# Vision tower kernel: GpSimd's elementwise work in the attention given to VectorE and ScalarE, k's block form made head by head, scales in one operation fewer

## Chip, cores and metric

The kernel runs on 1 core of one Trainium2 chip. The time is that of the device, in microseconds (us), from one launch; lower is better. The core has five engines with a program of their own each: PE (TensorE, matmuls and transposes), DVE (VectorE), ACT (ScalarE), POOL (GpSimd) and SP (SyncE, which only issues transfers here). They wait for each other by semaphores alone.

## What is computed

Sixteen images of 3x96x96 are cut into 36 patches each (576 tokens of 192 channels), and go through one layer: an attention whose every tensor is rounded to 8 bits with a scale taken from its own largest absolute value, and a mixture of 128 experts with 6 of them for a token.

```python
def fake_quant(x, bits=8):
    qmax = 127
    scale = jnp.maximum(jnp.max(jnp.abs(x)), 1e-08) / qmax
    return jnp.clip(jnp.round(x / scale), -qmax, qmax) * scale

h = tokens(x)                                  # patch convolution + positions
# attention, 12 heads of 16 channels, 36 tokens of an image see each other
qkv = layernorm(h) @ fake_quant(w_in).T
q, k, v = (fake_quant(t) for t in heads_of(qkv))
scores = fake_quant(q @ k.T / sqrt(16))
attn = fake_quant(softmax(scores))
ctx = fake_quant(attn @ v)
r = fake_quant(ctx @ fake_quant(w_out).T) + fake_quant(layernorm(h))
h = h + fake_quant((r - mean) / sqrt(var + 1e-05))   # mean, var over all tokens
h = h + moe(layernorm(h))                      # 128 experts, 6 for a token, and a shared one
```

Each `fake_quant` needs one number from a whole tensor before anything of it can be rounded. So the attention is a chain of global maxima, each of which must be known before the next stage begins.

## The kernel before

The whole kernel is written engine by engine, in the order in which each engine runs; there is no scheduler and no pool of buffers. One block of code for each engine holds all its instructions, and explicit semaphores order them between engines. SP's and POOL's transfers in the attention are few: SP has loaded the patches and shared weights before, and waits for the router's tables; POOL issues three zero fills behind its last maximum.

**A global maximum.** DVE reduces a tensor along the free axis into a column of `am` (semaphore `amax`); POOL reduces the column over the partitions (`all_max(first)`, L477, PARTITION_ALL_REDUCE into `gm`, semaphore `gmax`); DVE makes the scale and its inverse of it (`scale`, L1242 to L1251, four dependent instructions on one number, each linked to the next by a semaphore) and tells ACT (`scaled`). There are eleven of them (`all_max` of columns 0, 1, 2, 3 and 4 together, 5 to 10). In the attention they are: q and k (columns 3, 4), v (5), the scores (6), the attention weights (7), the context (8), the output (9), the normalised sum (10).

**q, k, v.** q, k and v lie as 96 partitions (six heads) x 2 halves (`c` or `kc`) x 576 tokens. ACT adds MAGIC (the rounding constant) after scaling (L653), DVE subtracts it. k is written in a block form: `k_blk` holds, for each image, six copies of the 36 keys, and in copy `h` all rows but those of head `h` are zero, so that one matmul of an image gives the scores of six heads. Before, it is one DVE multiplication by a 0/1 mask for each half (L1326, 3456 elements in a partition). v is treated alike with three copies (`v_rep`): ACT rounds it to bf16 (L666), POOL multiplies it by a mask (L489), PE turns it (L906), and ACT copies it to `v_blk` (L681).

**Scores.** The 16 images are 8 pairs; a pair `p` has one tile of 128 partitions (two images of 64 rows) x 432 (12 heads x 36 keys), `s[:, p, :]`. Row maxima are taken by DVE (L1350), the maximum is subtracted by DVE for pairs 0 to 4 (L1370, `DVE_DIFFS = 5`) and by POOL for pairs 5 to 7 (L498), ACT takes the exponential (L677), DVE sums (L1373) and takes the reciprocal (L1376). Then `all_max(7)`.

**Weights.** Each pair is multiplied by its rows' factors, by DVE for pairs 0 to 4 (L1384) and by POOL for pairs 5 to 7 (L503, `POOL_PAIRS = 3`), and rounded by DVE into `a_q` (L1395). PE turns it (L916), ACT copies (`aT`, L685), PE multiplies by `v_blk` (L925), and DVE takes the context's maxima (L1401). Then `all_max(8)`, the context's scale (L1405 behind it makes the next unit, `Y_U`), ACT's rounding (L694), turning, the output product, `all_max(9)`, the batch norm with `all_max(10)`, the second layer norm, the router and the shared expert (from about 134 us), and a loop over pairs of experts.

Of the kernel before, what the change touches and what calls it, by code (L numbers as in the profile page):

```python
# [133 lines left out]
def vit_tower(nc, patches, conv_w, conv_b, pos_table, w_in, w_out, w_gate, e_bias,  # L134
# [7 lines left out]
    with ExitStack() as ctx:  # L142
# [28 lines left out]
        sc = keep("sc", [128, 40])  # L171
# [11 lines left out]
        with ExitStack() as part:  # L183
# [14 lines left out]
            v_q = attn("v_q", [HALF, 2, TOKENS], BF16)  # L198
# [10 lines left out]
            headk_b = attn("headk_b", [HALF, HEADS_HALF * SEQ], BF16)  # L209
            headv_b = attn("headv_b", [HALF, REP * SEQ], BF16)  # L210
# [14 lines left out]
        def moe(name, shape, dt=F32):  # L225
# [46 lines left out]
         A_S, A_I, C_U, C_S, C_I, Y_U, Y_S, Y_I, R_S, R_I, T0) = range(26)  # L272

# [17 lines left out]
        v_scaled, v_shift, v_rounded = sem("v_scaled"), sem("v_shift"), sem("v_rounded")  # L291
# [3 lines left out]
        s_diff_by_pool = sem("s_diff_by_pool")  # L295
        a_scaled, factor_ready, a_by_pool = sem("a_scaled"), sem("factor_ready"), sem("a_by_pool")
# [164 lines left out]
        def _(pool):  # L461
# [23 lines left out]
            pool.wait_ge(consts_b, 4)  # L485

            for kc in range(2):
                pool.wait_ge(v_rounded, kc + 1)
                pool.tensor_tensor(v_rep[:, kc, :, :].rearrange("p b (a k) -> p b a k", a=REP),  # L489
                                   v_q[:, kc, :].rearrange("p (b k) -> p b k", b=IMAGES).unsqueeze(2).to_broadcast([HALF, IMAGES, REP, SEQ]),  # L490
                                   headv_b[:].rearrange("p (a k) -> p a k", a=REP).unsqueeze(1).to_broadcast([HALF, IMAGES, REP, SEQ]),
                                   ALU.mult).then_inc(vrep_ready, 1)

            for p in range(DVE_DIFFS, PAIRS):
                pool.wait_ge(s_shift, p - DVE_PAIRS + 1)
                pool.wait_ge(s_top, p + 1)
# [121 lines left out]
        def _(act):  # L618
# [46 lines left out]
            for kc in range(2):  # L665
                act.activation(v_q[:, kc, :], qkv[:, 4 + kc, :], ACT.Identity, bias=minus_magic[0:HALF, :]).then_inc(v_rounded, 1)  # L666

            act.activation(spare[:], zrow[0:1, 0:1], ACT.Exp)
            act.wait_ge(scaled, 5)
            for p in range(DVE_PAIRS, PAIRS):  # L670
                act.activation(s[:, p, :], s[:, p, :], ACT.Identity, bias=magic[:, :], scale=col(S_I)).then_inc(s_shift, 1)
            for p in range(PAIRS):
                if p < DVE_DIFFS:
                    act.wait_ge(s_diff, p + 1)
                else:
                    act.wait_ge(s_diff_by_pool, p - DVE_DIFFS + 1)
                act.activation(s[:, p, :], s[:, p, :], ACT.Exp, scale=col(S_S)).then_inc(e_done, 1)  # L677
# [162 lines left out]
        def _(pe):  # L840
# [388 lines left out]
        def _(dve):  # L1229
# [10 lines left out]
            def scale(first, unit, size, inverse, n):  # L1240
# [30 lines left out]
            dve.sem_inc(scaled, 1)  # L1271
            dve.wait_ge(wi_shift, 1)
# [9 lines left out]
            dve.tensor_copy(headv_b[:], cst[0:HALF, C_HEADV:C_HEADV + REP * SEQ]).then_inc(consts_b, 1)  # L1282
            link(dve.tensor_copy(headk_b[:], cst[0:HALF, C_HEADK:C_HEADK + HEADS_HALF * SEQ]))
# [414 lines left out]
```

## Time and profile before

| what | value |
|---|---|
| time, median of 3 runs | 326.31 us (324.06 to 327.51) |
| the profiled execution: its time | 325.2 us |
| its span, first to last instruction | 323.4 us |
| PE busy, share of the span | 249.2 us, 77% |
| DVE busy | 179.1 us, 55% |
| ACT busy | 107.7 us, 33% |
| POOL busy | 111.8 us, 35% |
| mean granted TensorE clock | 0.871 |
| chain that ended last | PE 65%, DVE 16%, issue 6%, DMA 4%, ACT 3%, POOL 3% |

All durations below are from this one profiled execution. Its span leaves 1.8 us of its time outside. The shares are averages over stages of different kinds: the patch product (to 25 us) and the experts (from about 134 us) keep PE full, the attention between them (42 to 120 us) does not. "issue" in the chain is time in which an engine waited for nothing that the profile shows.

### The profile page before, as it was taken

The page shows a single profiled execution, that of the slowest core. Times are in us where ns is not written, and L with a number is a line of the kernel's source. Part 1 is how long each engine was busy: PE and PEld are TensorE (multiplying, and loading weights), DVE is VectorE, ACT ScalarE, POOL GpSimd, SP SyncE. Part 2 cuts the span into 40 slices and gives each one's busy share as a digit, 9 for nine tenths or more (in the row PEclk, how much of TensorE's full clock was granted, in tenths as well). Part 3 has the DMA queues.
Part 4 walks back from the last instruction along what each step waited for, and adds up shares of the span by engine and source line. Part 5 has one row for each costly group of instructions (what it writes and reads, how often), then busy time and mean ns, then how long its engine had stood idle before and what let it go on. Part 6 is the DMA issues. An engine that isn't in the chain of part 4 may idle for free.

```text
span 323.4 us, 5792 instructions
## 1 busy us (share of the span) xinstructions
PE 249.2 (77%) x1636; PEld 154.8 (48%) x1639; DVE 179.1 (55%) x479; ACT 107.7 (33%) x239; POOL 111.8 (35%) x100
## 2 busy tenths in 40 slices
PE   3998962012546819899999999999999999999710
PEld 1884641012435404555666556655556655556410
DVE  0067369943655789473550166566666566665523
ACT  0044367915234502732434332223232233233100
POOL 8100000092120031035342245454564554654430
PEclk9799895555555878999999999999999999999975
DMA  7950000000000004400830199898898877788335
GB/s 261 283 199 0 1 0 1 0 2 0 0 0 2 0 0 138 128 2 0 287 113 2 46 309 313 249 285 255 265 303 306 257 238 236 261 294 290 67 96 149
DMA packets 19964, 45.58 MB, mean 141 GB/s; under 512 B 3735, under 2 KB 10276, under 8 KB 19950
## 3 DMA queue, kind: packets, MB, share of 16 engines
q1 hardware_dynamic: 13248, 37.87, 33.6%
q0 software_dynamic: 6032, 7.01, 10.1%
q10 hardware_dynamic: 670, 0.53, 0.6%
q8 instruction: 7, 0.11, 0.1%
q14 instruction: 7, 0.06, 0.1%
HBM read 42.44 MB, written 5.43 MB: 148 GB/s over the span
## 4 chain that ended last, share of the span: by engine, by line
PE 65%; DVE 16%; issue 6%; DMA 4%; ACT 3%; POOL 3%; SPq 1%; POOLq 0%; DVEq 0%
PE ps L1096 7%; PE ps L1113 7%; PE ps L1130 5%; PE ps L1136 5%; PE ps L854 4%; PE ps L1101 4%; PE ps L1120 4%; PE ps L1109 4%; PE ps L1020 3%; PE ps L884 3%; PE ps L988 2%; PE ps L1063 2%; PE ps L984 2%; DMA xp<-in_patches 2%; PE ps L987 2%
## 5 line engine op out<-in xcount | busy, mean ns | idle before, releaser
L527 POOL DMA_INDIRECT xt<-z_rows,at x28 | 30.3, 1081 | 17.6 <-issue 7.8
L1558 DVE SCALAR_TENSOR_TENSOR inner<-ps,cur,silu_g 128x464 f32<-128x464 f32 x26 | 18.1, 696 | 26.5 <-PE ps L1114 16.2
L477 POOL PARTITION_ALL_REDUCE gm<-am x10 | 4.6, 464 | 80.2 <-DVE am L1440 13.8
L537 POOL DMA_INDIRECT sums_low<-yrow,at x13 | 20.6, 1582 | 33.1 <-DVE yrow L1566 33.1
L756 ACT ACTIVATE xT<-ps 128x256 f32<-128x256 f32 x26 | 10.0, 383 | 56.6 <-PE ps L1063 56.6
L532 POOL DMA_INDIRECT sums_up<-yrow,at x13 | 20.7, 1589 | 17.3 <-ACT cur L777 15.8
L764 ACT ACTIVATE silu_g<-ps 128x464 f32<-128x464 f32 x26 | 14.5, 557 | 29.3 <-PE ps L1114 20.0
L844 PE MATMUL ps<-idle 128*128 128x512 bf16 x58 | 17.5, 462 | 8.6 <-DVEq L1443 7.0
L1096 PE MATMUL ps<-b_gu,xT 128*128 (+1 forms) x52 | 23.6, 576 | 0.3 <-issue 0.3
L1513 DVE TENSOR_TENSOR one_hot<-place,slot_b 96x1152 bf16<-96x1152 bf16 x16 | 21.6, 1347 | 3.6 <-issue 3.6
L1114 PE MATMUL ps<-s_gu,xT 128*64 128x464 f32 x52 | 23.0, 565 | 0.0
L1113 PE MATMUL ps<-b_gu,xT 128*64 (+1 forms) x52 | 23.0, 565 | 0.0
L521 POOL TENSOR_TENSOR sh_i<-sh_g,sh_u 128x464 f32<-128x464 f32 x9 | 10.6, 1179 | 35.6 <-ACT sh_u L739 25.4
L1130 PEld LDWEIGHTS ps<-b_d,innerT 116*128 116x128 f32 x104 | 17.5, 190 | 6.0 <-issue 4.9
L1562 DVE COPY innerT<-ps 116x512 f32<-116x512 f32 x26 | 18.0, 691 | 3.9 <-PE ps L1120 3.8
L1130 PE MATMUL ps<-b_d,innerT 116*128 x104 | 19.1, 327 | 1.0 <-DVE innerT L1562 1.0
L1136 PE MATMUL ps<-b_d,innerT 116*64 x104 | 19.1, 326 | 0.8 <-DVE innerT L1562 0.8
L1566 DVE COPY yrow<-ps 128x192 f32<-128x192 f32 x26 | 9.3, 358 | 18.8 <-PE ps L1130 11.6
L1137 PE MATMUL ps<-s_d,innerT 116*64 116x192 f32 x104 | 19.2, 327 | 0.0
L906 PE MATMUL ps<-ident_b,v_rep 96*108 96x96 bf16 x32 | 3.2, 294 | 19.6 <-POOL v_rep L489 19.6
L1136 PEld LDWEIGHTS ps<-b_d,innerT 116*64 116x64 f32 x104 | 14.1, 137 | 8.4 <-issue 7.1
L854 PE MATMUL ps<-cw,xp 128*96 128x192 f32 x72 | 14.8, 362 | 4.0 <-DMA xp<-in_patches 4.0
(250 smaller groups left out, 564.0 us busy)
## 6 DMA issues: line engine op xcount, KB each, us to landing
b_gu<-in_w_gate_up SPq DMA_DIRECT2D x14, 696.0 KB, 5.7
s_gu<-in_w_gate_up SPq DMA_DIRECT2D x13, 696.0 KB, 4.2
b_d<-in_w_down SPq DMA_DIRECT2D x13, 384.0 KB, 6.5
s_d<-in_w_down SPq DMA_DIRECT2D x13, 384.0 KB, 5.9
xp<-in_patches SPq DMA_DIRECT2D x6, 288.0 KB, 9.9
sh_gu<-in_ws_gu SPq DMA_DIRECT2D x2, 696.0 KB, 11.5
sums_low<-zrow POOLq DMA_DIRECT2D x1, 1008.0 KB, 6.5
sh_d<-in_ws_down SPq DMA_DIRECT2D x2, 384.0 KB, 13.1
```

Of the source, the lines that this page charges most:

```text
L527: pool.indirect_dma_start(xt[:, j, :], None, z_rows[:, :], bass.IndirectOffsetOnAxis(at[:, j:j + 1], 0), bounds_check=last_x, oob_is_err=F ...
L532: pool.indirect_dma_start(sums_up[:, :], bass.IndirectOffsetOnAxis(at[:, 2:3], 0), yrow[:, 0, :], None, bounds_check=last_up, oob_is_err=F ...
L537: pool.indirect_dma_start(sums_low[:, :], bass.IndirectOffsetOnAxis(at[:, 3:4], 0), yrow[:, 1, :], None, bounds_check=last_low, oob_is_err ...
L854: pe.matmul(dst, xp[:, t, c, :], cw[:, c, :], start=(c == 0), stop=False)
L1096: pe.matmul(ps[:, (GATE_BANKS, UP_BANKS)[up][0], 0:INNER], xT[:, 0, 0, :], big_upper(slot, up), start=True, stop=False)
L1113: pe.matmul(ps[some[0], banks[up], 0:INNER], xT[:, 1, 0, some[0]], big_upper(slot, up), start=False, stop=True)
L1114: mm = pe.matmul(ps[some[1], banks[up], 0:INNER], xT[:, 1, 0, some[1]], s_gu[:, up * INNER:(up + 1) * INNER], start=False, stop=True)
L1130: mm = pe.matmul(ps[:, 3, 0:D], innerT[:, 0, c, :], big_down(slot, c), start=(c == 0), stop=(c == DOWN_PARTS - 1))
L1136: pe.matmul(ps[0:REST, 3, 0:D], innerT[:, 1, c, 0:REST], big_down(slot, c), start=(c == 0), stop=(c == DOWN_PARTS - 1))
L1137: mm = pe.matmul(ps[REST:ROWS, 3, 0:D], innerT[:, 1, c, REST:ROWS], s_d[0:DOWN_ROWS, c, :], start=(c == 0), stop=(c == DOWN_PARTS - 1))
L1513: dve.tensor_tensor(one_hot[:, :, 0:CAP], place[:, :, bass.ds(big, 1)].to_broadcast([TT, NT, CAP]), slot_b[:, :].unsqueeze(1).to_broadcast ...
L1558: dve.scalar_tensor_tensor(inner[:, j, :], ps[:, UP_BANKS[j], 0:INNER], cur[:, j:j + 1], silu_g[:, j, :], ALU.mult, ALU.mult).then_inc(inn ...
```

## The change

POOL keeps in the attention only the maxima over partitions. Its three kinds of elementwise work go elsewhere: the subtraction of row maxima and the multiplication by factors for pairs 5 to 7 go to DVE; the masked copies of v go to ACT, which writes them from the scaled and shifted v at once: three activations for each half, one for each copy, with the mask's column as the scale and minus MAGIC times that column as the bias, half 0 ahead of the load of the exponential's table, half 1 between the shifts of the scores and the exponentials. k's block form becomes six tensor_scalar operations for each half, each with a [96, 1] factor column of the constants. The scale of a maximum is made in one instruction fewer (the division by 127 is folded into the first; for scales with a unit, that unit's 127th part is stored 26 columns further, by a linked operation elsewhere: `per_step`). The score's unit and the output's unit (`Y_U`) are now made after ACT has been told. Two mask copies (L1282, L1283) become one small operation.

```diff
-DVE_PAIRS, POOL_PAIRS = 2, 3
-DVE_DIFFS = 5
+DVE_PAIRS = 2
...
             all_max(6)
-            pool.wait_ge(consts_b, 4)
-            for kc in range(2):
-                pool.wait_ge(v_rounded, kc + 1)
-                pool.tensor_tensor(v_rep[:, kc, :, :].rearrange("p b (a k) -> p b a k", a=REP),
...
-                                   ALU.mult).then_inc(vrep_ready, 1)
-            for p in range(DVE_DIFFS, PAIRS):
...
-                pool.tensor_tensor(src, src, row[:, 0, p * HEADS:(p + 1) * HEADS].unsqueeze(2).to_broadcast([128, HEADS, SEQ]), ALU.subtract).then_inc(s_diff_by_pool, 1)
             all_max(7)
-            for p in range(PAIRS - POOL_PAIRS, PAIRS):
-                pool.wait_ge(factor_ready, 1)
...
-                pool.tensor_tensor(src, src, row[:, 2, p * HEADS:(p + 1) * HEADS].unsqueeze(2).to_broadcast([128, HEADS, SEQ]), ALU.mult).then_inc(a_by_pool, 1)
             all_max(8)
...
             act.wait_ge(v_shift, 1)
-            for kc in range(2):
-                act.activation(v_q[:, kc, :], qkv[:, 4 + kc, :], ACT.Identity, bias=minus_magic[0:HALF, :]).then_inc(v_rounded, 1)
+            def v_of_heads(kc):
+                for a in range(REP):
+                    act.activation(v_rep[:, kc, :, a * SEQ:(a + 1) * SEQ], qkv[:, 4 + kc, :].rearrange("p (b k) -> p b k", b=IMAGES), ACT.Identity,
+                                   bias=minus_head[:, a:a + 1], scale=cst[0:HALF, C_HEADV + a * SEQ:C_HEADV + a * SEQ + 1]).then_inc(vrep_ready, 1)
+            act.wait_ge(consts_b, 4)
+            v_of_heads(0)
             act.activation(spare[:], zrow[0:1, 0:1], ACT.Exp)
             act.wait_ge(scaled, 5)
             for p in range(DVE_PAIRS, PAIRS):
                 act.activation(s[:, p, :], s[:, p, :], ACT.Identity, bias=magic[:, :], scale=col(S_I)).then_inc(s_shift, 1)
+            v_of_heads(1)
             for p in range(PAIRS):
-                if p < DVE_DIFFS:
-                    act.wait_ge(s_diff, p + 1)
-                else:
-                    act.wait_ge(s_diff_by_pool, p - DVE_DIFFS + 1)
+                act.wait_ge(s_diff, p + 1)
...
-                    pe.wait_ge(vrep_ready, 2)
+                    pe.wait_ge(vrep_ready, 2 * REP)
...
                 if unit is None:
-                    link(dve.tensor_scalar(col(T0), gm[:, first:first + 1], TINY, None, ALU.max))
+                    link(dve.tensor_scalar(col(size), gm[:, first:first + 1], TINY, 1.0 / QMAX, ALU.max, ALU.mult))
                 else:
-                    link(dve.tensor_scalar(col(T0), gm[:, first:first + 1], col(unit), TINY, ALU.mult, ALU.max))
-                link(dve.tensor_scalar(col(size), col(T0), 1.0 / QMAX, None, ALU.mult))
+                    link(dve.tensor_scalar(col(size), gm[:, first:first + 1], col(unit + PER_STEP), TINY / QMAX, ALU.mult, ALU.max))
...
+            def per_step(unit):
+                link(dve.tensor_scalar(col(unit + PER_STEP), col(unit), 1.0 / QMAX, None, ALU.mult))
...
             two = [sc[:, i:i + 2] for i in (T0, Q_S, Q_I)]
-            link(dve.tensor_scalar(two[0], gm[:, 3:5], col(WI_S), TINY, ALU.mult, ALU.max))
-            link(dve.tensor_scalar(two[1], two[0], 1.0 / QMAX, None, ALU.mult))
-            dve.scalar_tensor_tensor(col(S_U), col(Q_S), 1.0 / float(np.sqrt(HD)), col(K_S), ALU.mult, ALU.mult)
+            link(dve.tensor_scalar(two[1], gm[:, 3:5], col(WI_S + PER_STEP), TINY / QMAX, ALU.mult, ALU.max))
             link(dve.reciprocal(two[2], two[1]))
             dve.tensor_scalar(two[2], two[2], col(WI_S), None, ALU.mult).then_inc(scaled, 1)
+            link(dve.scalar_tensor_tensor(col(S_U), col(Q_S), 1.0 / float(np.sqrt(HD)), col(K_S), ALU.mult, ALU.mult))
+            per_step(S_U)
...
                 link(dve.tensor_scalar(k_q[:, c, :], qk[:, 2 + c, :], MAGIC, None, ALU.subtract))
-                dve.tensor_tensor(k_blk[:, c, :, :].rearrange("p b (h k) -> p b h k", h=HEADS_HALF),
...
-                                  ALU.mult).then_inc(kblk_ready, 1)
+                for head in range(HEADS_HALF):
+                    column = C_HEADK + head * SEQ
+                    ins = dve.tensor_scalar(k_blk[:, c, :, head * SEQ:(head + 1) * SEQ], k_q[:, c, :].rearrange("p (b k) -> p b k", b=IMAGES),
+                                            cst[0:HALF, column:column + 1], None, ALU.mult)
+                ins.then_inc(kblk_ready, 1)
...
-                if p <= DVE_DIFFS:
-                    src = s[:, p - 1, :].rearrange("p (h k) -> p h k", h=HEADS)
-                    dve.wait_ge(s_top, p)
-                    dve.tensor_tensor(src, src, heads(row, 0, p - 1), ALU.subtract).then_inc(s_diff, 1)
+                src = s[:, p - 1, :].rearrange("p (h k) -> p h k", h=HEADS)
+                dve.wait_ge(s_top, p)
+                dve.tensor_tensor(src, src, heads(row, 0, p - 1), ALU.subtract).then_inc(s_diff, 1)
...
             for p in range(PAIRS + 1):
-                if p < PAIRS - POOL_PAIRS:
+                if p < PAIRS:
                     src = s[:, p, :].rearrange("p (h k) -> p h k", h=HEADS)
                     ins = dve.tensor_tensor(src, src, heads(row, 2, p), ALU.mult)
...
             scale(8, C_U, C_S, C_I, 8)
+            dve.sem_inc(scaled, 1)
             link(dve.tensor_tensor(col(Y_U), col(C_S), col(WO_S), ALU.mult))
-            dve.sem_inc(scaled, 1)
+            per_step(Y_U)
```

The program of POOL in the attention, before: `gm<-am` are the maxima (the piece begins with those of columns 5 and 6), and the rows that name only ISA are instructions that the compiler put between two kinds of work.

```order
L477 ISA gm<-am 128x1 x2
L489 ISA
L489 TENSOR_TENSOR v_rep<-v_q,headv_b 96x1728 x2
L498 TENSOR_TENSOR s<-s,row 128x432 x3
L477 ISA
L477 ISA gm<-am 128x1
L503 ISA
L503 TENSOR_TENSOR s<-s,row 128x432 x3
L477 ISA
L477 ISA gm<-am 128x1 x3
L509 DMA z_rows<-zrow 16x1x24
```

The same piece of POOL's program in the change.

```order
L473 ISA
L473 ISA gm<-am 128x1 x3
L473 ISA gm<-am 128x2
L473 ISA gm<-am 128x1 x6
L487 DMA z_rows<-zrow 16x1x24
```

All elementwise rows between the maxima are gone, and with them four rows of bare ISA; the maxima stand in one row. The next elementwise row (L521 before, `sh_i`, behind the fills) has its own bare ISA row in both.

ACT's program from the copies of the scores to the copies of `v_blk`, before:

```order
L660 ACTIVATE s<-ps 128x432 x8
L663 ACTIVATE qkv<-qkv,magic,sc 96x1152
L666 ACTIVATE v_q<-qkv,minus_magic 96x576 x2
L668 ACT_TABLE_LOAD
L668 ACTIVATE spare<-zrow 1x1
L671 ACTIVATE s<-s,magic,sc 128x432 x6
L677 ACTIVATE s<-s,sc 128x432 x8
```

And in the change:

```order
L638 ACTIVATE s<-ps 128x432 x8
L641 ACTIVATE qkv<-qkv,magic,sc 96x1152
L647 ACTIVATE v_rep<-qkv,minus_head,cst 96x16x36 x3
L652 ACT_TABLE_LOAD
L652 ACTIVATE spare<-zrow 1x1
L655 ACTIVATE s<-s,magic,sc 128x432 x6
L647 ACTIVATE v_rep<-qkv,minus_head,cst 96x16x36 x3
L659 ACTIVATE s<-s,sc 128x432 x8
```

The two `v_q` activations became six `v_rep` ones, three of them behind the six shifts and ahead of the first exponential. No activation table is added.

## Rows read from the trace of the kernel before

**Rows 1.** Chain that ended last, attention: start us, us, what

```profile
65.76 2.50 issue
...
76.56 3.50 issue
...
81.32 6.06 issue
...
93.83 2.20 issue
```

**Rows 2.** Timeline of POOL: start, us, what, [idle before <-releaser]

```profile
65.00 6.53 POOL L489 TENSOR_TENSOR v_rep<-v_q,headv_b 96x1728 bf16<-96x1728 bf16 x2 [7.31 <-DVE row L1350]
...
80.06 0.38 POOL L477 PARTITION_ALL_REDUCE gm<-am  x1 [5.91 <-issue]
87.38 2.79 POOL L503 TENSOR_TENSOR s<-s,row 128x432 f32<-128x432 f32 x3 [6.94 <-issue]
96.03 0.38 POOL L477 PARTITION_ALL_REDUCE gm<-am  x1 [5.87 <-issue]
104.67 0.35 POOL L477 PARTITION_ALL_REDUCE gm<-am  x1 [8.26 <-DVE am L1417]
```

**Rows 3.** Line L477 by itself: ns min/median/max, first and last start

```profile
L477 POOLq MODIFY_POOL_CONFIG  x6: 1/6/79, 9.3 to 90.4; - x6
```

**Rows 4.** Timeline of DVE, block form of k

```profile
45.30 1.96 DVE L1326 TENSOR_TENSOR k_blk<-k_q,headk_b 96x3456 bf16<-96x3456 bf16 x1
47.17 0.45 DVE L1331 TENSOR_SCALAR q_q<-qkv 96x576 bf16<-96x576 f32 x1
47.54 0.45 DVE L1325 TENSOR_SCALAR k_q<-qkv 96x576 bf16<-96x576 f32 x1
```

**Rows 5.** DVE groups by form, 0 to 135 us: busy us, mean ns | idle before

```profile
L1384 DVE TENSOR_TENSOR s<-s,row 128x432 f32<-128x432 f32 x5 | 3.0, 603 | 0.1
...
L1248 DVE TENSOR_SCALAR sc<-sc 128x1 f32<-128x1 f32 x9 | 1.4, 154 | 0.3
...
L1325 DVE TENSOR_SCALAR k_q<-qkv 96x576 bf16<-96x576 f32 x2 | 0.9, 452 | 0.9 <-ACT qkv L653 0.9
...
L1273 DVE TENSOR_SCALAR wi_q<-wi_q 96x1152 f32<-96x1152 f32 x1 | 0.8, 756 | 2.1 <-ACT wi_q L627 2.1
...
L1446 DVE TENSOR_SCALAR sums_in<-sums_in,sc 96x576 f32<-96x576 f32 x1 | 0.5, 515 | 0.1
```

**Rows 6.** Timeline of DVE, sums of exponentials and weights

```profile
65.63 2.63 DVE L1373 TENSOR_REDUCE row<-s 128x12 f32<-128x432 f32 x5
...
75.50 0.75 DVE L1376 RECIPROCAL row<-row 128x96 f32<-128x96 f32 x1
...
82.81 0.60 DVE L1384 TENSOR_TENSOR s<-s,row 128x432 f32<-128x432 f32 x1
...
83.62 0.60 DVE L1384 TENSOR_TENSOR s<-s,row 128x432 f32<-128x432 f32 x1
```

**Rows 7.** Timeline of ACT

```profile
43.91 1.63 ACT L653 ACTIVATE qkv<-qkv,magic,sc 96x576 f32<-96x576 f32 x2 [2.17 <-DVE sc L1321]
...
55.55 1.44 ACT L666 ACTIVATE v_q<-qkv,minus_magic 96x576 bf16<-96x576 f32 x2
...
59.07 3.94 ACT L671 ACTIVATE s<-s,magic,sc 128x432 f32<-128x432 f32 x6 [0.56 <-DVEq L1355]
62.91 2.82 ACT L677 ACTIVATE s<-s,sc 128x432 f32<-128x432 f32 x5
...
74.74 2.90 ACT L681 ACTIVATE v_blk<-ps 108x768 bf16<-108x768 bf16 x4
...
87.33 0.41 ACT L685 ACTIVATE aT<-ps 108x288 bf16<-108x288 bf16 x1 [0.54 <-PE ps L916]
...
92.13 0.41 ACT L685 ACTIVATE aT<-ps 108x288 bf16<-108x288 bf16 x1 [0.54 <-PE ps L916]
```

**Rows 8.** Stage table: window, its us, busy us (count) of PE, PEld, DVE, ACT, POOL, granted clock, DMA share, GB/s

```profile
85.00:86.00 1.00, 1.00 (x15) 0.82 (x14) 0.62 (x3) 0.41 (x1) 0.00 (x0) 0.50 0.00 0
```

More of the change, by code:

```diff
@@ L170, in vit_tower @@
         gm = keep("gm", [128, 12])
-        sc = keep("sc", [128, 40])
+        sc = keep("sc", [128, 52])
         magic = keep("magic", [128, 1])
@@ L197, in vit_tower @@
             qk = qkv[:, 0:4, :]
-            v_q = attn("v_q", [HALF, 2, TOKENS], BF16)
+            minus_head = attn("minus_head", [HALF, REP])
             v_rep = attn("v_rep", [HALF, 2, IMAGES, REP * SEQ], BF16)
@@ L208, in vit_tower @@
             aT = attn("aT", [REP * SEQ, PAIRS, GROUPS, 2, SLOT], BF16)
-            headk_b = attn("headk_b", [HALF, HEADS_HALF * SEQ], BF16)
-            headv_b = attn("headv_b", [HALF, REP * SEQ], BF16)
             c_t = attn("c_t", [128, PAIRS, D])
@@ L272, in vit_tower @@
          A_S, A_I, C_U, C_S, C_I, Y_U, Y_S, Y_I, R_S, R_I, T0) = range(26)
+        PER_STEP = 26
         def col(i, p=128):
@@ L290, in vit_tower @@
         qk_shift, kblk_ready, q_ready = sem("qk_shift"), sem("kblk_ready"), sem("q_ready")
-        v_scaled, v_shift, v_rounded = sem("v_scaled"), sem("v_shift"), sem("v_rounded")
+        v_scaled, v_shift = sem("v_scaled"), sem("v_shift")
         vrep_ready, v_turned, vblk_ready = sem("vrep_ready"), sem("v_turned"), sem("vblk_ready")
@@ L294, in vit_tower @@
         s_shift, s_diff, e_done, a_ready = sem("s_shift"), sem("s_diff"), sem("e_done"), sem("a_ready")
-        s_diff_by_pool = sem("s_diff_by_pool")
-        a_scaled, factor_ready, a_by_pool = sem("a_scaled"), sem("factor_ready"), sem("a_by_pool")
+        a_scaled, factor_ready = sem("a_scaled"), sem("factor_ready")
         aT_done, aT_ready, c_done, c_shift, c_ready = sem("aT_done"), sem("aT_ready"), sem("c_done"), sem("c_shift"), sem("c_ready")
@@ L484, in _ @@
             all_max(6)
-            pool.wait_ge(consts_b, 4)
-            for kc in range(2):
-                pool.wait_ge(v_rounded, kc + 1)
-                pool.tensor_tensor(v_rep[:, kc, :, :].rearrange("p b (a k) -> p b a k", a=REP),
-                                   v_q[:, kc, :].rearrange("p (b k) -> p b k", b=IMAGES).unsqueeze(2).to_broadcast([HALF, IMAGES, REP, SEQ]),
-                                   headv_b[:].rearrange("p (a k) -> p a k", a=REP).unsqueeze(1).to_broadcast([HALF, IMAGES, REP, SEQ]),
-                                   ALU.mult).then_inc(vrep_ready, 1)
-            for p in range(DVE_DIFFS, PAIRS):
-                pool.wait_ge(s_shift, p - DVE_PAIRS + 1)
-                pool.wait_ge(s_top, p + 1)
-                src = s[:, p, :].rearrange("p (h k) -> p h k", h=HEADS)
-                pool.tensor_tensor(src, src, row[:, 0, p * HEADS:(p + 1) * HEADS].unsqueeze(2).to_broadcast([128, HEADS, SEQ]), ALU.subtract).then_inc(s_diff_by_pool, 1)
             all_max(7)
-            for p in range(PAIRS - POOL_PAIRS, PAIRS):
-                pool.wait_ge(factor_ready, 1)
-                src = s[:, p, :].rearrange("p (h k) -> p h k", h=HEADS)
-                pool.tensor_tensor(src, src, row[:, 2, p * HEADS:(p + 1) * HEADS].unsqueeze(2).to_broadcast([128, HEADS, SEQ]), ALU.mult).then_inc(a_by_pool, 1)
             all_max(8)
@@ L1271, in _ @@
             dve.sem_inc(scaled, 1)
+            per_step(WI_S)
             dve.wait_ge(wi_shift, 1)
@@ L1281, in _ @@
             dve.tensor_copy(ones_b[:], ones).then_inc(consts_b, 1)
-            dve.tensor_copy(headv_b[:], cst[0:HALF, C_HEADV:C_HEADV + REP * SEQ]).then_inc(consts_b, 1)
-            link(dve.tensor_copy(headk_b[:], cst[0:HALF, C_HEADK:C_HEADK + HEADS_HALF * SEQ]))
+            dve.tensor_scalar(minus_head[:], cst[0:HALF, C_HEADV:C_HEADV + REP * SEQ].rearrange("p (a k) -> p a k", a=REP)[:, :, 0], -MAGIC, None, ALU.mult).then_inc(consts_b, 1)
             def layer_norm(dst, ready, n):
@@ L1325, in _ @@
                 link(dve.tensor_scalar(k_q[:, c, :], qk[:, 2 + c, :], MAGIC, None, ALU.subtract))
-                dve.tensor_tensor(k_blk[:, c, :, :].rearrange("p b (h k) -> p b h k", h=HEADS_HALF),
-                                  k_q[:, c, :].rearrange("p (b k) -> p b k", b=IMAGES).unsqueeze(2).to_broadcast([HALF, IMAGES, HEADS_HALF, SEQ]),
-                                  headk_b[:].rearrange("p (h k) -> p h k", h=HEADS_HALF).unsqueeze(1).to_broadcast([HALF, IMAGES, HEADS_HALF, SEQ]),
-                                  ALU.mult).then_inc(kblk_ready, 1)
+                for head in range(HEADS_HALF):
[3 more added lines that the diff above has]
+                ins.then_inc(kblk_ready, 1)
                 dve.wait_ge(qk_shift, 2 * c + 2)
@@ L1389, in _ @@
                 if p >= 1:
-                    if p - 1 >= PAIRS - POOL_PAIRS:
-                        dve.wait_ge(a_by_pool, p - PAIRS + POOL_PAIRS)
-                    elif p >= 2:
+                    if p >= 2:
                         dve.wait_ge(a_scaled, p - 1)
@@ L1397, in _ @@
             link(dve.tensor_tensor(col(C_U), col(A_S), col(V_S), ALU.mult))
+            per_step(C_U)
             for p in range(0, PAIRS, 2):
```

## Prediction

> **What bounds the kernel now.** I read the chain of waits first, since the attention is a string of global maxima and busy shares say little there. On it stand four stretches of "issue" next to GpSimd's work: 2.50 us ahead of the mask product of v, then 3.50, 6.06 and 2.20 us [rows 1]. "issue" means that nothing in the trace is waited for, so I asked the timeline of POOL what stands on both sides of them. Each is a pause between an elementwise product and a maximum, in either direction: 7.31, 5.91, 6.94 and 5.87 us [rows 2]. Where two maxima follow each other the second starts on its input: the row at 104.67 us sat idle 8.26 us, but waiting for DVE [rows 2]. Line L477's own rows show instructions MODIFY_POOL_CONFIG up to 90.4 us, right behind the last elementwise work [rows 3]. So the pause comes from the change of kind of work, not from idleness, and part of it hides behind other engines. The stage table says that PE is at its lower level in this stage (0.50, that is 1.2 GHz) even in a microsecond that it fills [rows 8].
>
> The Trainium skill's GPSIMD Engine Reference (section 2.1, Instruction dispatch) says that the first call to a freshly loaded GpSimd kernel pays a code load of about 6 us, behind MODIFY_POOL_CONFIG. The trace agrees: 5.9 to 7.3 us [rows 2]. The sum below does not use the page's figure.
>
> **The change part by part**, in order of time, each as microseconds taken from the path that sets the end.
>
> *Scales of q and k, and k's block form.* One linked operation on one number goes: 9 such rows have 1.4 us busy and 0.3 idle, so 0.19 us each [rows 5]. ACT starts 0.19 earlier. A k half now takes (47.17 - 45.30) = 1.87 us until the next instruction [rows 4], for 3456 elements. It becomes six operations of 576 elements, bf16 in and out, with a pointer factor. The trace has no such form. I build it: an operation of 576 f32 elements with constants takes 0.37 us from its start to the next one's (47.17 to 47.54 [rows 4]); a pointer operand adds 0.06 (515 against 452 ns for 576 elements [rows 5]): 0.43. This is the upper bound, if 16-bit inputs bring nothing: six take 2.58, 0.7 more per half. Doubling the elements from 576 to 1152 costs 304 ns [rows 5], 0.53 ns an element, so if 16-bit halves this, 0.15 goes: 0.28 each, 1.68 for six, 0.19 less per half. What speaks for it: the bf16 product of 3456 elements takes 1954 ns and the f32 one of 432 takes 603 [L1326 in rows 4, L1384 in rows 5], eight times the elements in 3.2 times the time, so 16-bit does speed DVE up here. I take 0.28. Half 0's gain is not cashed, as the next k_q needs ACT's third activation, which has only moved by the 0.19; half 1's is. Together **0.38**; with the upper bound, a loss of about 1.2.
>
> By the Trainium skill, VectorE: DVE Perf Modes (the perf-mode tier table), tensor_scalar on bf16 runs at four elements a cycle and tensor_tensor at two, which favours the new form; the same page's section on the TRN2 errata charges a fixed 58 cycles for each instruction and warns of many small ones. As an estimate by that page, six cost 6 x (58 + 144) cycles = 1.26 us, and the sum would be 0.42 us larger in half 1 than mine.
>
> *Scales of v and of the scores.* Two links, 0.38 us on DVE's own path (before, POOL's maxima were ready by then). But ACT comes a little later: its three `v_rep` take (half 0) about 2.4 us by the pace of the 576-element activations with scale and bias (1.63 for two, L653 [rows 7]) where two `v_q` took 1.44 [rows 7], and the table load and the six shifts behind them now start near 59.5 instead of 59.07 [rows 7]. DVE's third row maximum waits for the first shift: 0.16 given back. **0.22**.
>
> *Subtractions and v.* Before, DVE is through with its maxima and subtractions at 65.63 and sums five pairs [rows 6], then waits for POOL's three subtractions, which queue behind 7.31 us of pause and 6.53 us of mask products [rows 2], until the reciprocal at 75.50. In the change DVE does three more subtractions and all eight sums without a wait for POOL. The pace of such rows is 0.51 us (five in 2.63 with the last one's 0.60 [rows 6]); 65.63 + 3 x 0.51 + 8 x 0.51 + 0.09 = 71.33. **4.17**. Does ACT hold it? Its shifts end near 63.4, three `v_rep` of half 1 2.4 later at 65.8, eight exponentials at 0.56 (2.82 for five [rows 7]) at 70.3; DVE takes the last sum at 70.55 less 0.2. So ACT is level with DVE, nearly late: each 0.1 us more on each of the six `v_rep` costs up to 0.6 from here. PE turns v from about 66 on and ACT's `v_blk` copies end 2.90 us [rows 7] behind the exponentials, at 73.2, ahead of the first `a_q`, at about 75.
>
> *The maximum of the weights (all_max 7).* It starts 3.50 us late [rows 1]; between maxima alone the wait is below 0.1 us. **3.43**, and a link in its scale **0.19**.
>
> *Weights.* Before, factor at 81.32, POOL pauses 6.06 us [rows 1] and multiplies pairs 5 to 7 from 87.38 on [rows 2]; the last aT copy starts at 92.13 [rows 7]. In the change DVE goes on alone at 0.81 us a pair (82.81 to 83.62 [rows 6]), faster than PE and ACT, whose pace is 0.95 us (a copy of 0.41 behind 0.54 idle, the row at 87.33 [rows 7]). That is the fifth copy; the eighth would start at 87.33 + 3 x 0.95 = 90.18. **1.95**. DVE's three extra products are hidden behind PE's pace.
>
> *The maximum of the context (all_max 8).* 2.20 us late [rows 1], less 0.09: **2.11**. Its scale loses a link and `Y_U` moves behind the signal, **0.38**; ACT's rounding of four tiles covers `Y_U` and its 127th part. *Scales 9 and 10*: one link each, **0.38**. The other scales and the copies of masks lie at the load or under PE's patch product: nothing.
>
> *Not moved:* the maxima keep their order, POOL's three fills stay behind the last one, and the pause before the shared expert's first product stays, hidden by the norm and the router, which POOL waits for. From 134 us on nothing is changed, and PE bounds it; it should move as a block.
>
> Sum: 0.38 + 0.22 + 4.17 + 3.43 + 0.19 + 1.95 + 2.11 + 0.38 + 0.38 = **13.2 us**. Against the profiled execution's 325.2 us that is 312.0; against the median of the three runs, 326.31, which is 1.1 above it, 313.1. I take 312.5.
>
> **Rivals.**
>
> *A, the pause stays at the maxima.* If POOL paused for something else than the change of work (a stale input, a long idle), 3.43 + 2.11 us stay and the time is 318.0. Against it: the maxima at 104.67 us that waited 8.26 us for DVE began at once [rows 2], and the order has no bare ISA row between maxima any more. Chance 3%.
>
> *B, DVE gets 16-bit nothing from the head-by-head form,* or ACT's `v_rep` is dearer by 0.2 us each. The first gives 1.6 us back (314.1), the second about 1.2 (313.7). For it: neither form is in the trace, both write runs of 36 with gaps. Chance 17%.
>
> *C, PE comes up to its higher level in the weights stage.* There PE would now work 8 us without the gap that POOL's pause makes. Then DVE's 0.81 us sets the pace and the eighth copy starts 1 us earlier, and the clock may last into the context's turning: 311.3 or slightly less. Against it: the clock is 0.50 in a filled microsecond of that stage [rows 8]. Chance 15%.
> The Trainium skill, TensorE: Matmul & The Clock Gate (Part 1), says that the array runs at half rate after idleness and at full rate after sustained work, which is what this case would need; no row here shows a stage of this length at work.
>
> *D, slower than before.* `v_rep` on ACT decides this: six activations with two pointer operands, a strided bf16 output, in front of the exponentials. For it: POOL's form of the same work cost 6.53 us [rows 2], and every us more on each of the six is up to 6 us on the path. The 13.2 us are gone if each costs 2.3 us more than 0.8, and it is slower by 1% from 2.9 us more, 3.7 us each; at 4 us each the time is 325.2 - 13.2 + 19 = 331. Against it: two pointers and 576 elements cost 0.8 us at L653 [rows 7]. Chance 2%.
>
> **How the numbers follow.** Forecast 63%, B 17%, C 15%, A 3%, D 2%. The predicted time is the forecast's, 312.5. Runs before spread from 324.06 to 327.51, which puts 310.9 to 314.3 around it; C takes 1.2 more off, and the page-free bound of B adds 1.6: 309.0 to 316.5, with A and D outside and some left for what I mis-sized. A measurement can tell about 1%, 3.3 us, from no change. Only D, or errors of 10 us, lead there: faster by over 1% 0.96, within 1% 0.02, slower 0.02.
>
> **What would show each step.** In the changed profile: POOL's maxima for columns 7 and 8 start within 0.1 us of DVE's `am`, and no MODIFY_POOL_CONFIG stands between 10 and 100 us; the reciprocal of the sums follows the last sum with no wait on ACT, 4.4 to 5 us earlier; `k_blk` rows follow at 0.28 us (0.43 or more would be B); `v_rep` rows at 0.8 us; aT copies at 0.95 us through all eight, or 0.8 with a granted clock of 1.00 (C); the stage from the logits to the end as long as before, within 1 us. If that last stage grows or shrinks by several us, the sum is wrong where I assumed a block that moves. The prediction is also wrong if ACT's exponentials end behind DVE's seventh sum.

## The result, and the profile after

| | before | after |
|---|---|---|
| time, median | 325.19 us (322.93 to 327.51, 4 runs) | 311.31 us (310.70 to 312.74, 4 runs) |
| ratio, 95% interval | | 0.9568 (0.9521 to 0.9616): faster |
| profiled execution, span | 323.4 us | 310.0 us |
| POOL busy | 111.8 us | 99.5 us |
| DVE busy | 179.1 us | 178.7 us |

The forecast was 312.5 us in 309.0 to 316.5. An execution more than 1.5% above the fastest of its kernel is counted slow: it stays in the medians and ranges below, but not in the ratios (317.17 us in the experiment on ACT, 328.70 us of the kernel before in the first four experiments). The changed kernel's timeline of POOL in the attention, in place of [rows 2] (start us, us, what, and in brackets the idle time before and its releaser):

```profile
51.85 0.35 POOL L473 PARTITION_ALL_REDUCE gm<-am  x1 [8.69 <-DVE am L1323]
56.94 0.35 POOL L473 PARTITION_ALL_REDUCE gm<-am  x1 [4.74 <-DVE am L1332]
71.93 0.35 POOL L473 PARTITION_ALL_REDUCE gm<-am  x1 [14.64 <-DVE am L1361]
83.65 0.35 POOL L473 PARTITION_ALL_REDUCE gm<-am  x1 [11.37 <-DVE am L1386]
```

Each of these maxima now waits for DVE's `am` and for nothing else. The configuration changes, by line L473 alone (in place of [rows 3]), are two, both at 9.3 us, ahead of the first maximum of all:

```profile
L473 POOLq MODIFY_POOL_CONFIG  x2: 82/82/82, 9.3 to 9.3; - x2
```

DVE's timeline, k's block form (in place of [rows 4]), then the subtractions, sums, reciprocal and the maxima of the weights and the context (in place of [rows 6]):

```profile
45.39 1.76 DVE L1313 TENSOR_SCALAR k_blk<-k_q,cst 96x576 bf16<-96x576 bf16 x6
47.07 0.45 DVE L1317 TENSOR_SCALAR q_q<-qkv 96x576 bf16<-96x576 f32 x1
47.52 0.46 DVE L1310 TENSOR_SCALAR k_q<-qkv 96x576 bf16<-96x576 f32 x1
...
66.60 4.16 DVE L1357 TENSOR_REDUCE row<-s 128x12 f32<-128x432 f32 x8
70.80 0.75 DVE L1360 RECIPROCAL row<-row 128x96 f32<-128x96 f32 x1
71.58 0.25 DVE L1361 TENSOR_REDUCE am<-row 128x1 f32<-128x96 f32 x1
...
83.40 0.16 DVE L1386 TENSOR_REDUCE am<-row 128x1 f32<-128x4 f32 x1
```

Six head operations take 47.07 - 45.39 = 1.68 us, 0.28 each. The eight sums run as one block without a wait. ACT's timeline (in place of [rows 7]):

```profile
55.34 2.38 ACT L647 ACTIVATE v_rep<-qkv,minus_head,cst 96x576 bf16<-96x576 f32 x3
...
59.14 3.92 ACT L655 ACTIVATE s<-s,magic,sc 128x432 f32<-128x432 f32 x6
62.97 2.37 ACT L647 ACTIVATE v_rep<-qkv,minus_head,cst 96x576 bf16<-96x576 f32 x3
65.25 4.46 ACT L659 ACTIVATE s<-s,sc 128x432 f32<-128x432 f32 x8
...
80.91 0.41 ACT L667 ACTIVATE aT<-ps 108x288 bf16<-108x288 bf16 x1 [0.55 <-PE ps L898]
81.86 0.41 ACT L667 ACTIVATE aT<-ps 108x288 bf16<-108x288 bf16 x1 [0.55 <-PE ps L898]
```

The exponentials end at 69.71 us, the eighth sum starts at about 70.16 (the block's end, 70.76, less one row of 0.60): ACT is 0.45 us early. The aT copies keep the pace of 0.95 us to the last. The stage table for two microseconds of that stage (in place of [rows 8]):

```profile
77.00:78.00 1.00, 1.00 (x15) 0.82 (x16) 1.00 (x3) 0.41 (x1) 0.00 (x0) 0.50 0.00 0
...
80.00:81.00 1.00, 1.00 (x20) 0.82 (x18) 0.99 (x2) 0.45 (x2) 0.00 (x0) 0.50 0.00 0
```

PE is shown full from 76 to 82 us and stays at 0.50, its lower level of 1.2 GHz.

**A ruler for the experiments.** Total times of one kernel scatter by 2 to 5 us, and the traces show where most of it arises: the `am` row of q and k, the last one before the first changed part, stands at 42.25 us before, 42.54 after, and between 40.62 and 44.71 in the other profiled executions below. The stretch from it to the `am` row of the last maximum (column 10) does not scatter: 62.81 us in the changed kernel and 62.82 in its repetition. These two rows of the changed kernel are

```profile
42.54 0.16 DVE L1299 TENSOR_REDUCE am<-row 96x2 f32<-96x8 f32 x1
...
105.35 0.35 DVE L1424 TENSOR_REDUCE am<-s 96x1 f32<-96x192 f32 x1
```

In the kernel before they stand 76.10 us apart:

```profile
42.25 0.16 DVE L1314 TENSOR_REDUCE am<-row 96x2 f32<-96x8 f32 x1
...
118.35 0.35 DVE L1440 TENSOR_REDUCE am<-s 96x1 f32<-96x192 f32 x1
```

The change takes 13.29 us from the stretch. In the nine traces whose kernels differ up to the reciprocal of the sums in nothing that DVE waits for, that row stands 28.25 to 28.27 us behind the first `am` row, so differences of 0.3 us can be read. All "stretch" figures below are of this kind, one profiled execution each.

### The profile page after: what moved, and what is told of

The parts are those of the page before. It is cut to its first block, busy times and chain, and to the rows that moved or that the text cites. A ratio compares the mean times of both kernels' runs of the same rounds, so it can differ in the third digit from the quotient of the medians.

```text
span 310.0 us, 5791 instructions
## 1 busy us (share of the span) xinstructions
PE 250.0 (81%) x1639; PEld 154.9 (50%) x1639; DVE 178.7 (58%) x488; ACT 110.4 (36%) x243; POOL 99.5 (32%) x92
## 4 chain that ended last, share of the span: by engine, by line
PE 69%; DVE 18%; DMA 5%; ACT 3%; issue 2%; POOL 1%; ACTq 0%; SPq 0%; POOLq 0%; DVEq 0%
PE ps L1078 7%; PE ps L1095 7%; PE ps L1112 6%; PE ps L1118 5%; PE ps L1083 4%; PE ps L1102 4%; PE ps L1091 4%; PE ps L836 3%; PE ps L1002 3%; DMA pos<-in_pos_table 3%; PE ps L866 3%; PE ps L970 2%; PE ps L1045 2%; PE ps L966 2%; PE ps L969 2%
## 5 line engine op out<-in xcount | busy, mean ns | idle before, releaser
L473 POOL PARTITION_ALL_REDUCE gm<-am x10 | 4.6, 459 | 93.5 <-DVE am L1361 14.6
L826 PE MATMUL ps<-idle 128*128 128x512 bf16 x61 | 18.6, 469 | 7.6 <-DVEq L1427 6.5
L1102 PE MATMUL ps<-cst,inner 128*116 128x128 f32 x104 | 16.0, 276 | 0.0
## 6 DMA issues: line engine op xcount, KB each, us to landing
sh_d<-in_ws_down SPq DMA_DIRECT2D x2, 384.0 KB, 13.2
```

Source lines behind the costliest of these rows:

```text
L1102: mm = pe.transpose(ps[0:DOWN_ROWS, 2, c * ROWS:(c + 1) * ROWS], inner[:, j, c * DOWN_ROWS:(c + 1) * DOWN_ROWS], ident)
```

## Experiments

**Does GpSimd pause at a change of work?** Four kernels on one chip (before: 326.95 us, median of 7). The first gives POOL the products of pairs 5 to 7 back.

```diff
             all_max(7)
+            for p in range(PAIRS - POOL_PAIRS, PAIRS):
+                pool.wait_ge(factor_ready, 1)
...
+                pool.tensor_tensor(src, src, row[:, 2, ...], ALU.mult).then_inc(a_by_pool, 1)
             all_max(8)
```

> The changed kernel, but POOL again multiplies pairs 5 to 7 by their factors (three products between the maxima 7 and 8). Theory (GpSimd pauses at each change between elementwise work and maxima, 5.9 to 7.3 us): after maximum 7 ends at 72.28 us the products start about 6.9 us later, at 79.2, end at 82.0; the eighth aT copy starts near 84 instead of 81.86; maximum 8 starts 5.9 us behind the products, at 87.9, instead of about 85.7: about 4.3 us slower than the changed kernel's 311.3, 315.6. Rival (POOL's pace was the cost, not pauses; each product 0.9 us): the products start at 73 us and end at 75.7, nothing is late, 311.3 or less.

Measured: 316.11 us (314.15 to 317.02), ratio to before 0.9669 (0.9584 to 0.9754); stretch 67.63 us, 4.82 more. Its POOL timeline:

```profile
72.52 0.35 POOL L473 PARTITION_ALL_REDUCE gm<-am  x1 [14.63 <-DVE am L1365]
80.22 2.79 POOL L485 TENSOR_TENSOR s<-s,row 128x432 f32<-128x432 f32 x3 [7.35 <-issue]
88.88 0.38 POOL L473 PARTITION_ALL_REDUCE gm<-am  x1 [5.87 <-issue]
```

Both pauses are back, though DVE's `am` for the second maximum was there at 86.66. The 0.5 us above the expectation is the first pause, 7.35 where I had put 6.9. 2.79 us of products, moved off DVE, make the path 4.8 us longer. (In the changed kernel maximum 8 starts at 83.65 us and not at 85.7 as the expectation has it; only from 83.65 does its 4.3 follow.)

The other three put one product of four elements, whose result nobody reads, at three places; the one ahead of maximum 7 waits for the eighth exponential first.

```diff
+            pool.tensor_tensor(tick[:, 0:4], tick[:, 4:8], tick[:, 4:8], ALU.mult)
```

> The changed kernel with one elementwise product of 4 elements (its result is not used) on POOL right behind maximum 6. Theory (two pauses, each running from the end of the last work): product at 57.3 + 7.3 = 64.6 us, maximum 7 could start at 70.5 and its input comes at 71.8, so both pauses hide: 311.3, no change. Rival (a maximum behind elementwise work pays its pause only when it is called, whenever that is): maximum 7 starts 5.9 us late, 317.

> The same 4-element product on POOL, but waiting for the eighth exponential (69.7 us), so just ahead of maximum 7. Theory: the pause back runs from the product's end, maximum 7 starts at about 75.7 instead of 71.93, 3.8 us slower: 315.1. Rival (the pause is in proportion to the elementwise work, or comes from sharing with VectorE while much is moved): a product of 4 elements costs below 0.2 us, 311.4.

> The same 4-element product on POOL right behind maximum 7. Theory: product at 72.28 + 6.9 = 79.2 us, maximum 8 not before 79.3 + 5.9 = 85.2 where its input is ready at 83.6: 1.5 us slower, 312.8. Rival (pause in proportion to the work): 311.4.

| place of the product | stretch | more than 62.81 | expected | time, median | ratio to before |
|---|---|---|---|---|---|
| behind maximum 6 | 62.88 | 0.07 | 0 | 312.42 | 0.9581 (0.9502 to 0.9661) |
| ahead of maximum 7 | 66.72 | 3.91 | 3.8 | 316.21 | 0.9689 (0.9613 to 0.9766) |
| behind maximum 7 | 64.83 | 2.02 | 1.5 | 314.36 | 0.9629 (0.9549 to 0.9708) |

The three timelines of POOL around the product, in the table's order:

```profile
64.95 0.19 POOL L485 TENSOR_TENSOR tick<-tick 128x4 f32<-128x4 f32 x1 [6.97 <-issue]
72.66 0.38 POOL L477 PARTITION_ALL_REDUCE gm<-am  x1 [7.52 <-DVE am L1366]
```

```profile
68.08 0.20 POOL L486 TENSOR_TENSOR tick<-tick 128x4 f32<-128x4 f32 x1 [12.49 <-ACT s L665]
74.11 0.38 POOL L477 PARTITION_ALL_REDUCE gm<-am  x1 [5.83 <-issue]
```

```profile
81.50 0.46 POOL L486 TENSOR_TENSOR tick<-tick 128x4 f32<-128x4 f32 x1 [7.04 <-issue]
87.80 0.38 POOL L477 PARTITION_ALL_REDUCE gm<-am  x1 [5.84 <-issue]
```

A fifth of a microsecond of work costs nothing or 3.9 us, by its place alone. (Of the 0.5 us above the expectation behind maximum 7, 0.36 is the product itself, 0.46 us where I had put 0.1.) The pauses on both sides of four elements are as long as those around three products of 128x432: 6.97 and 7.04 us ahead of a product, 5.83 and 5.84 behind it. So the pause has nothing to do with how much is computed, it runs in the background of other engines, and it is paid only where its end is later than the maximum's input. The rival of a cost in proportion to work falls, and so does rival A of the prediction.

**Do the rest's parts add?** Each is undone alone; then both, which leaves only GpSimd's work moved.

```diff
-                for head in range(HEADS_HALF):
...
-                    ... dve.tensor_scalar(k_blk[... head ...], k_q[...], cst[0:HALF, column:column + 1], None, ALU.mult)
+                dve.tensor_tensor(k_blk[:, c, :, :]..., k_q[:, c, :]..., headk_b[:]..., ALU.mult)
```

> The changed kernel with k's block form as before (one product of 3456 elements with a mask for each half). By the rows of the changed kernel six head operations take 1.68 us until the next instruction and the old product 1.87. Theory of the sum: about 0.3 us longer from the maximum of q and k (its am row) to the one of the normalised sum (am, column 10), which is 62.81 us in the changed kernel: 63.1. Rival (small instructions cost what they save): 62.8. In total time either is below what three rounds can tell.

```diff
-                    link(dve.tensor_scalar(col(size), gm[:, first:first + 1], col(unit + PER_STEP), TINY / QMAX, ALU.mult, ALU.max))
+                    link(dve.tensor_scalar(col(T0), gm[:, first:first + 1], col(unit), TINY, ALU.mult, ALU.max))
+                link(dve.tensor_scalar(col(size), col(T0), 1.0 / QMAX, None, ALU.mult))
...
```

The scale of q and k goes back in the same way, and the output's unit again stands ahead of the signal to ACT.

> The changed kernel with the scales made as before (one more linked instruction each, the output's unit ahead of the signal to ACT). Theory: 0.19 us at each of the scales for q and k, v, scores, weights, context (twice), output, less 0.16 that ACT gives back: the stretch between the two am rows is 1.2 us longer, 64.0. Rival (the links overlap with waiting for POOL or ACT): below 0.5 us, 63.3.

The third has both of these edits.

> The kernel before with only GpSimd's elementwise work moved away (k's block form and the scales as before). If the parts add: the stretch from the am row of q and k to the am row of column 10 is 62.81 + 0.32 + 1.42 = 64.55 us, so this part alone takes 11.55 of the 13.29 us that the change takes from the stretch (76.10 before). Rival (the parts hide each other, since ACT and DVE are nearly level): more than 0.4 us off that sum.

| kernel | stretch | more than 62.81 | expected | time, median | ratio to before |
|---|---|---|---|---|---|
| k as before | 63.13 | 0.32 | 0.3 | 312.66 | 0.9578 (0.9519 to 0.9637) |
| scales as before | 64.23 | 1.42 | 1.2 | 314.24 | 0.9634 (0.9594 to 0.9674) |
| both as before | 64.43 | 1.62 | 1.74 | 314.72 | 0.9659 (0.9588 to 0.9730) |

The first two ran beside the kernel before at 325.90 us (median of 6), the third on another chip beside 325.12 (median of 7). They add within 0.12 us. The scales cost 0.2 us more than expected, because the expectation still took off 0.16 for ACT, which is not given back (see below). Moving GpSimd's work is worth 76.10 - 64.43 = 11.67 us of the 13.29, the scales and k the rest. Behind the stretch, up to the router's first row, both kernels with the scales as before take 15.38 us against 14.72 with k alone as before, so in all the scales are worth 0.66 us more than the table shows. The k part is below what the totals can tell; its stretch rests on one execution each, but the changed kernel and its repetition agree within 0.01 us, and the 0.3 us stand already at the reciprocal (28.56 against 28.25 to 28.27).

**Is ACT nearly late?**

```diff
             v_of_heads(1)
+            for i in range(2):
+                act.activation(v_more[:, i, :]..., qkv[:, 5, :]..., ACT.Identity, bias=minus_head[:, 0:1], scale=...)
```

> The changed kernel with two more activations of the v_rep form on ACT ahead of the exponentials (their result is not used), 0.77 us each, 1.54 in all. Theory (ACT is nearly level with DVE there: the exponentials end 0.4 us ahead of the eighth sum): the stretch between the am rows is 1.1 us longer, 63.9. Rival (ACT has room, DVE bounds the stage alone): no change, 62.8.

Measured: stretch 63.88, 1.07 more; 312.62 us (310.65 to 317.17), ratio 0.9591 (0.9536 to 0.9645), which tells nothing of it. DVE now waits for ACT at the first sum:

```profile
65.51 4.42 DVE L1361 TENSOR_REDUCE row<-s 128x12 f32<-128x432 f32 x8 [0.75 <-ACT s L663]
```

The two activations hold ACT for 1.52 us (from 63.32 to the first exponential at 64.84) and cost 1.07: it had 0.45 us to spare, as read above.

**Does TensorE's level set the pace of the weights stage?** Filling matmuls on unused data, at the end of what PE does before it waits: 14 behind the turning of v and 8 behind the last product with v. A second kernel has 22 and 12 there, and 20 in place of the 10 that the changed kernel has ahead of the mean.

```diff
+            keep_busy(14, 3)
             pe.wait_ge(vblk_ready, 4)
...
             pe.wait_ge(aT_ready, PAIRS)
+            keep_busy(8, 3)
```

> The changed kernel with PE kept busy by 14 matmuls of 512 columns on unused data behind the turning of v, and 8 behind the last product with v. Theory (TensorE's lower clock level sets the 0.95 us pace of the weights stage; dense work brings the higher level): granted clock 1.00 in the weights stage, aT copies every 0.81 us, eighth copy 1 us earlier; turning and output product 1 us shorter: the stretch between the am rows 2 us shorter, 60.8, total 309.3. Rival (the level does not rise, or the pace is PE's issue and ACT's copy, not the clock): 62.8 and 311.3, or later where the filling matmuls run over.

Measured: 311.19 us (308.83 to 311.86), ratio 0.9523 (0.9470 to 0.9575); stretch 62.19, 0.62 less, not 2. The level rose and fell again (stage table):

```profile
71.00:72.00 1.00, 1.00 (x5) 0.37 (x4) 0.97 (x3) 1.00 (x3) 0.00 (x0) 0.68 0.00 0
72.00:73.00 1.00, 1.00 (x7) 0.41 (x6) 0.62 (x2) 1.00 (x2) 0.25 (x1) 1.00 0.00 0
...
78.00:80.00 2.00, 1.86 (x28) 1.50 (x27) 2.00 (x6) 0.82 (x2) 0.00 (x0) 0.62 0.00 0
80.00:82.00 2.00, 2.00 (x27) 1.63 (x25) 1.93 (x7) 0.82 (x2) 0.00 (x0) 0.50 0.00 0
```

The fillers ended too early: PE stood idle for 1.94 us before the first turning of a pair, and for 1.90 us before the mean's products:

```profile
75.52 0.40 PE L899 MATMUL ps<-ident_b,a_q 128*108 128x128 bf16 x4 [1.94 <-DVE a_q L1379]
...
94.24 3.46 PE L935 MATMUL ps<-sums_in,cst 96*96 96x192 f32 x12 [1.90 <-DVE sums_in L1411]
```

While the level was high, the copies came every 0.81 us (a copy of 0.41 behind 0.40 idle), and 0.95 us again afterwards. So TensorE's level does set this pace. At the output the kernel had gained 1.36 us, but behind the gap before the mean the mean's products took 3.46 us in place of 2.73.

> The changed kernel with more filling matmuls: 22 behind the turning of v, 12 behind the last product with v, and 20 in place of 10 ahead of the mean. With 14, 8 and 10 the level rose to 1.00 at 71.7 us, but PE ran dry before the first a_q and fell back at 78.8, and ran dry again before the mean, whose products then took 3.46 us instead of 2.73. Theory: without the dry spots the stretch is about 1.0 us shorter at the eighth aT copy, 1.4 more to the output's maximum and nothing is given back at the mean: 60.6 us, total 309. Rival (fillers run over into work that waits): above 62.2.

> As the run with 22, 12 and 20 filling matmuls, and two more of 128 columns for each pair in the weights stage. If the level still falls within the eight pairs in that run, here it stays at 1.00 and the eighth aT copy starts 38.3 us behind the am row of q and k (39.32 in the changed kernel); if the fillers take PE's time instead, the pace is above 0.81 us and nothing is gained over that run.

The second kernel closed both gaps: its stretch is 60.46 us, 2.36 less than the changed kernel's, and its level stays at 1.00 through the stage; the pairs end at DVE's pace of 0.81 us, the last one 0.61 behind the seventh:

```profile
78.05 0.41 ACT L667 ACTIVATE aT<-ps 108x288 bf16<-108x288 bf16 x1 [0.40 <-PE ps L899]
78.86 0.41 ACT L667 ACTIVATE aT<-ps 108x288 bf16<-108x288 bf16 x1 [0.40 <-PE ps L899]
79.47 0.41 ACT L667 ACTIVATE aT<-ps 108x288 bf16<-108x288 bf16 x1 [0.20 <-PE ps L899]
```

The third, with two small fillers for each pair, has 60.60: the level was held already and nothing is gained.

In totals, beside the changed kernel repeated on the same chip:

> The changed kernel itself again, beside the others on one chip. The stretch between the two am rows should repeat within 0.1 us (62.81), the total within a few us, as the time at which the patches' weights and pixels land differs between executions: 310 to 313.

| kernel | stretch | time, median | ratio to before |
|---|---|---|---|
| changed kernel, repeated | 62.82 | 310.40 (309.59 to 311.74) | 0.9531 (0.9456 to 0.9606) |
| 22, 12, 20 fillers | 60.46 | 309.63 (308.03 to 311.36) | 0.9518 (0.9441 to 0.9596) |
| and two for each pair | 60.60 | 311.25 (309.28 to 312.50) | 0.9543 (0.9460 to 0.9625) |

The repetition comes out at 62.82 and 310.4, as expected. From the `am` row of q and k to the end of the span the second kernel takes 306.2 - 41.46 = 264.7 us against 308.4 - 41.16 = 267.2 in the repetition, so what it gains is kept to the end of that execution. But the medians differ by 0.8 us only, within the scatter of the load ahead of the stretch. Whether the kernel with fillers is faster in total stays open; it needs more runs than were made.

## Why the prediction was right, and where it was off

The stretches between milestones, each measured from the `am` row of q and k, before and after, beside the sum's terms:

| up to | before | after | gained here | predicted |
|---|---|---|---|---|
| `am` of v (k's form, one link) | 9.57 | 9.07 | 0.50 | 0.38 |
| reciprocal of the sums (two links, v, subtractions) | 33.25 | 28.26 | 4.49 | 0.22 + 4.17 = 4.39 |
| eighth aT copy (maximum 7, link, weights) | 49.88 | 39.32 | 5.57 | 3.43 + 0.19 + 1.95 = 5.57 |
| `am` of the output (maximum 8, two links) | 62.17 | 49.08 | 2.53 | 2.11 + 0.38 = 2.49 |
| `am` of column 10 (one link) | 76.10 | 62.81 | 0.20 | 0.19 |

- *The pauses* were read rightly as belonging to the change between elementwise work and maxima, and the tick kernels show it. The Trainium skill's page GPSIMD Engine Reference (section 2.1, Instruction dispatch) has about 6 us for the first call to a freshly loaded kernel; here every change pays, 5.8 to 5.9 us to a maximum and 6.9 to 7.4 to an elementwise product.
- *k's block form*: 0.28 us an operation, as built from neighbouring rows, and not the upper bound of 0.43. The price of the pointer, 0.06, was read from two rows that differ in the type of the output too; the one-number rows of the changed kernel that differ in the pointer alone (L1229 with 0.21 us, L1227 with 0.15) give the same. That 16 bits halve the time for each element was an assumption, and its coming out is in part luck. The estimate by the Trainium skill, VectorE: DVE Perf Modes (the TRN2 errata), 1.26 us for six, is 0.42 below the measured 1.68; the measurement decides. The Trainium skill, VectorE: DVE Perf Modes (the perf-mode tier table), has bf16 faster than f32 for tensor_scalar, and the trace agrees: 0.28 us from start to start here against 0.37 for 576 f32 elements in [rows 4]. The term came out 0.12 larger than 0.38. Most of it is the score's unit, which had been issued between two links on the path and which I had left out: ACT's first rounding starts 1.66 us behind the `am` row before and 1.38 after, 0.28 less and not 0.19.
- *"0.16 given back" by ACT* is the step that failed: the shifts began at 59.14 and not near 59.5. The three `v_rep` took 2.38 us, as forecast; left out was that ACT's copies of the scores ahead of them would start earlier with PE (8.08 us behind the `am` row, 8.59 before). DVE's row maxima did not wait. The margin that I had called "level with DVE, nearly late" was 0.45 us.
- *Weights*: pace and end as forecast. From the first product with factors to the eighth copy it is 10.79 us before and 8.85 after, 1.94 less against 1.95.
- *The last maximum's scale* was mis-sized: 0.19 us forecast, 0.76 measured. From the `am` of column 10 to the router's first row (`choice`, at 133.84 before and 120.08 after) the kernel before takes 15.49 us and the changed one 14.73. 0.17 of the difference is the link. 0.24 is the last section's first point; 0.35 is a wait of DVE for the maximum, 0.67 us in the trace before and 0.32 in all the others, whose cause stays open (before, then after):

```profile
120.64 0.15 DVE L1245 TENSOR_SCALAR sc<-gm 128x1 f32<-128x1 f32 x1 [0.67 <-POOL gm L477]
```

```profile
107.29 0.15 DVE L1227 TENSOR_SCALAR sc<-gm 128x1 f32<-128x1 f32 x1 [0.32 <-POOL gm L473]
```

- *From the router on, a block that moves*: `choice` to the end is 189.56 us before, 189.92 after and 189.70 in the repetition. Right.
- Rivals: A falls by the tick kernels; B by 0.28 us for a head and 0.79 us (2.38 / 3) for a `v_rep`; C by the granted clock of 0.50; D by the result. What C would be worth, the kernel with 22, 12 and 20 fillers shows: 1.31 us at the eighth copy, where the prediction had 1, and 2.36 us over the whole stretch.

The total was forecast 1.2 us high: the saving of 13.2 us is 0.7 short of the 13.9 between the medians (13.4 between the profiled spans), and the starting point, taken between 325.2 and 326.3, was half a microsecond above the median of four runs, 325.19.

That the saving of the spans, 13.4 us, lies so near to 13.2 is partly luck. From the first `am` row to the router the change saves 13.29 + 0.76 = 14.05 us, 0.85 more than the sum; 0.29 us of it is lost ahead of the stretch and 0.36 behind `choice`, in parts that the change does not touch.

## What to carry to other kernels

Look on GpSimd for alternation between elementwise work and partition maxima, not for busy time: each change costs 5.8 to 7.4 us that the trace shows only as "issue", in the background where there is time and on the path where a maximum is due. Before changing a string of dependent stages, find two rows around it that do not scatter, and judge small parts by that stretch: 2.36 us of stretch showed as 0.8 us between two medians here. And a price missing in the trace can be built from a pair of rows that differ in size and a pair that differ in one operand: 0.28 us was forecast that way, with one assumption on 16 bits, and measured.

## What the runs showed of the hardware that was not expected

- With one linked instruction more in the last scale, a DVE operation of 576 f32 elements behind it is longer. It takes 0.52 us in the changed kernel, 0.90 with the scales as before (the same with both parts as before) and 0.76 in the kernel before. The timelines of DVE and POOL, changed kernel first, then scales as before, then the kernel before:

```profile
108.35 0.52 DVE L1431 TENSOR_SCALAR qkv<-sums_in,sc 96x576 f32<-96x576 f32 x1
...
108.42 0.98 POOL L490 DMA_DIRECT2D sums_low<-zrow  x1
```

```profile
110.79 0.90 DVE L1429 TENSOR_SCALAR qkv<-sums_in,sc 96x576 f32<-96x576 f32 x1
...
110.46 0.95 POOL L490 DMA_DIRECT2D sums_low<-zrow  x1
```

```profile
121.32 0.52 DVE L1446 TENSOR_SCALAR sums_in<-sums_in,sc 96x576 f32<-96x576 f32 x1
121.87 0.76 DVE L1447 TENSOR_SCALAR qkv<-sums_in,sc 96x576 f32<-96x576 f32 x1
...
121.29 1.08 POOL L512 DMA_DIRECT2D sums_low<-zrow  x1
```

POOL issues its last zero fill at the same time: from 108.42 us on in the changed kernel, 0.07 behind the row's start, and from 110.46 on with the scales as before, 0.33 ahead of it (0.58 ahead in the kernel before). Both long rows end 0.26 to 0.28 us behind the end of that issue. To stand beside it is not enough, as the row at 121.32 took 0.52 us within it. That the order of the two changes with the length is what the traces show; that it is the cause was not tried.

- TensorE's granted clock stayed at 0.50 through six microseconds in which the stage table shows PE full of turnings and small products. The added filling matmuls brought it to 1.00 in all three kernels that had them. It stayed there through the same turnings in the two whose fillers reached up to the first turning, and fell back to 0.50 within them in the one where PE had stood idle for 1.94 us before.
